# Token routing of the mixture of experts: dense gating, or scatter into capacity places and gather back

**Profiler page.** How to read it: one execution, slowest core, us unless ns; L and a number is a source line. 1 busy time by engine, 2 the same in 40 slices (tenths; PEclk the granted TensorE clock), 3 DMA queues, 4 the chain that set the end, 5 groups by cost and what they waited for, 6 DMA issues and landing times.

```text
span 2430.0 us, 38348 instructions
## 1 busy us (share of the span) xinstructions
PE 2038.2 (84%) x14066; PEld 897.6 (37%) x14066; DVE 1686.1 (69%) x3124; ACT 1538.0 (63%) x1937; POOL 882.0 (36%) x1362
## 2 busy tenths in 40 slices
PE   3662999926789999999999999999999999988651
PEld 2331666611223333333343333333433333333321
DVE  7667121236678888888878887888778888886456
ACT  2441323203567788888777877888788887768442
POOL 2542202012334444443444434444444444333331
PEclk9776999956999999999999999999999999989665
DMA  1000000032332334333333344332253334321100
GB/s 49 1 1 2 34 12 24 0 82 53 64 64 68 70 89 97 85 70 80 80 80 75 80 90 78 86 85 62 60 108 88 79 71 92 86 52 36 32 6 9
DMA packets 148642, 144.40 MB, mean 59 GB/s; under 512 B 30887, under 2 KB 136163, under 8 KB 148451
## 3 DMA queue, kind: packets, MB, share of 16 engines
q1 hardware_dynamic: 148463, 142.05, 26.3%
HBM read 79.01 MB, written 60.51 MB: 57 GB/s over the span
## 4 chain that ended last, share of the span: by engine, by line
PE 56%; DVE 14%; issue 4%; ACT 4%; POOL 1%; DMA 1%; SPq 0%; POOLq 0%; DVEq 0%; ACTq 0%
PE ps L1268 14%; PE ps L1232 7%; PE ps L1221 6%; DVE smax L1766 6%; PE ps L1346 6%; PE ps L1387 4%; PE ps L1378 4%; PE ps L1280 4%; ACT big L1501 2%; DVE rot L1782 2%; PE ps L1321 2%; PE ps L1305 2%; PE ps L1243 1%; PE ps L1255 1%; PE ps L1338 1%
## 5 line engine op out<-in xcount | busy, mean ns | idle before, releaser
L1501 ACT ACTIVATE big<-ps 128x1024 f32<-128x1024 f32 x960 | 955.6, 1026 | 264.6 <-PE ps L1232 246.0
L1766 DVE TENSOR_REDUCE smax<-ps 128x2 f32<-128x1024 f32 x768 | 921.7, 1221 | 271.7 <-PE ps L1221 265.9
L1268 PE MATMUL ps<-big,vaug 128*32 128x512 f32 x3072 | 414.1, 618 | 3.2 <-ACT big L1501 3.1
L1221 PE MATMUL ps<-k,q 49*128 49x512 bf16 x1536 | 294.9, 392 | 68.5 <-DVE smax L1766 34.5
L1232 PE MATMUL ps<-q,k 52*128 52x512 bf16 x1536 | 296.7, 389 | 11.9 <-DVE smax L1766 5.3
L1697 POOL CAST mparts<-smax 128x16 bf16<-128x16 f32 x96 | 19.4, 202 | 574.5 <-DVE smax L1766 574.5
L1221 PEld LDWEIGHTS ps<-k,q 49*128 49x128 bf16 x1536 | 72.9, 94 | 318.2 <-DVE smax L1766 106.3
L697 DVE SCALAR_TENSOR_TENSOR state<-ps,share,state 128x128 f32<-128x128 f32 x128 | 36.0, 344 | 196.0 <-PE ps L668 196.0
L1346 PE MATMUL ps<-xnT,w 128*128 128x512 f32 x288 | 167.5, 668 | 0.9 <-ACT xnT L1538 0.9
L685 ACT ACTIVATE big<-ps 128x512 f32<-128x512 f32 x128 | 76.5, 598 | 144.7 <-PE ps L659 144.7
L1773 DVE TENSOR_REDUCE maxima<-ps 128x8 f32<-128x616 f32 x192 | 144.6, 794 | 31.5 <-PE ps L1255 30.0
(11 more groups left out here) (290 smaller groups left out, 2982.2 us busy)
## 6 DMA issues: line engine op xcount, KB each, us to landing
q<-scratch_queries SPq DMA_DIRECT2D x48, 384.0 KB, 6.1
k<-scratch_keys SPq DMA_DIRECT2D x48, 384.0 KB
cq<-scratch_cross_queries SPq DMA_DIRECT2D x48, 384.0 KB, 5.9
scratch_queries<-rparts SPq DMA_DIRECT2D x24, 384.0 KB, 2.4
scratch_keys<-rparts SPq DMA_DIRECT2D x24, 384.0 KB, 2.6
scratch_cross_queries<-rparts SPq DMA_DIRECT2D x24, 384.0 KB, 2.5
scratch_queries<-rparts SPq DMA_DIRECT2D x24, 256.0 KB, 2.7
scratch_keys<-rparts SPq DMA_DIRECT2D x24, 256.0 KB, 3.2
```

The costliest lines, as they stand in the source:

```text
L1221: last = nc.tensor.matmul(out[:, u], m.q6[rows, v % 2, 2 * g + pr, qt * P:(qt + 1) * P], m.k6[rows, v % 2, 2 * g + pr, :], start=True, sto ...
L1268: last = nc.tensor.matmul(m.ps[32 * j:32 * j + 32, pv_bank, :], of_head(m.vaug, v % 2 * TB + kt, g, j), of_quad("self", q)[:, j, :], start ...
L1501: nc.scalar.activation(of_quad(kind, p // 2)[:, p % 2 * 2:p % 2 * 2 + 2, :], banks("exp" if kind == "self" else "cross exp", p), ACT.Exp, ...
L1766: nc.vector.tensor_reduce(m.smax[:, n % 2, qt, :, pr], banks("max", i), AX.X, ALU.max).then_inc(s_read["self"], 1)
```

**Timings so far.**

- time, median of 3 runs: 2422.79 us (2421.81 to 2427.86)
- span of the profiled execution: 2430.0 us
- its busy time: PE, DVE, ACT, POOL: 2038.2, 1686.1, 1538.0, 882.0 us
- granted TensorE clock, 220 to 245 us, 245 to 270, 270 to 360: 0.51, 0.94, 1.00
- PE busy in 245 to 270, 270 to 300, 300 to 330 us: 25.00, 30.00, 30.00 us

**Reference program.**

```python
def _moe_forward(x, w_g, c_fc, c_proj):
    B, T, D = x.shape
    N = B * T
    xf = x.reshape(N, D)
    logits = xf @ w_g
    topv, topi = jax.lax.top_k(logits, TOP_K)
    full = jnp.full_like(logits, NEG_INF)
    full = full.at[jnp.arange(N)[:, None], topi].set(topv)
    probs = jax.nn.softmax(full, axis=-1)
    capacity = int(TOP_K * CAP_FACTOR * N / N_EXP)
    capacity += capacity % 2
    mask = jax.nn.one_hot(jnp.swapaxes(topi, 0, 1), N_EXP, dtype=jnp.int32)
    rank = jnp.cumsum(mask.reshape(TOP_K * N, N_EXP), axis=0).reshape(TOP_K, N, N_EXP) - 1
    mask = mask * (rank < capacity)
    rank_sel = jnp.sum(mask * rank, axis=-1)
    wts = jnp.sum(mask * probs[None], axis=-1)
    cb = jnp.zeros((N, N_EXP, capacity), x.dtype)
    tok = jnp.arange(N)
    for k in range(TOP_K):
        cb = cb.at[tok, topi[:, k], rank_sel[k]].add(wts[k])
    sec_mask = (cb != 0).astype(x.dtype)
    exp_batches = jnp.einsum('nec,nd->ecd', sec_mask, xf)
    h = jax.nn.gelu(jnp.einsum('ecd,edh->ech', exp_batches, c_fc), approximate=False)
    exp_out = jnp.einsum('ech,ehd->ecd', h, c_proj)
    out = jnp.einsum('nec,ecd->nd', cb, exp_out)
    return out.reshape(B, T, D)
...
x = x + _L0_ffn_ref(_layernorm(x, axis=-1), L0_ffn_w_g, L0_ffn_c_fc, L0_ffn_c_proj)
```

**Patch.**

`route_tokens` and `some_experts` become one stage, `mixture`. VectorE works out a place for each of a token's two choices: row `e * 640 + rank` of a DRAM table `sent`, or a spare row behind the table where the rank is too high. GpSimd writes the normalised rows there by 32 indirect transfers, each of 128 rows of 512 bytes. When all have landed, each expert's 640 rows are loaded, turned by TensorE, copied by VectorE, run through both matmuls in two halves of 320 columns (up) and five tiles (down), copied and stored to the table `answers`. When all experts are stored, GpSimd fetches the rows back by 32 indirect transfers, and VectorE adds them with their gates to `x`. The table `sent` is cleared during the slot steps. The ranks over tiles are now summed on TensorE by extra matmuls, in place of VectorE's chain over 16 tiles. The fill of the layers' buffers is done once instead of twice.

```diff
 CAPACITY += CAPACITY % 2
+SLOT_TILES = CAPACITY // P
+SLOTS = EXPERTS * CAPACITY
...
+            chain.link(pool.iota(m.spare_rows[:].rearrange("p k t -> p (k t)"), [[P, TOP_K * T]], base=SLOTS, channel_multiplier=1))
+            chain.link(pool.tensor_copy(m.spare[:], m.spare_rows[:]))
...
+            zeros = m.kc6[:].rearrange("p b i n -> p (b i n)").bitcast(F32)
+            per = SLOTS * D // P // 5
+            clear = a["sent"][0:SLOTS].rearrange("(p r) d -> p (r d)", p=P)
+            for i in range(5):
+                sp.dma_start(clear[:, i * per:(i + 1) * per], zeros[:, 0:per]).then_inc(cleared, 16)
+            sp.wait_ge(cleared, 16 * 5)
...
-def route_tokens(nc, a, m, sem):
...
+def mixture(nc, a, m, sem, sent, fetched):
...
+    half = CAPACITY // 2
+
+    def slots(rows, e):
+
+        return rows[e * CAPACITY:(e + 1) * CAPACITY].rearrange("(p j) d -> p j d", j=SLOT_TILES)
...
+            def load_weights(e):
+                u = e % AT_ONCE
+                if e >= AT_ONCE:
+                    sp.wait_ge(o_ps, e - AT_ONCE + 1)
+                sp.dma_start(m.fc[:, u], a["c_fc"][e]).then_inc(w_in[u], 16)
+                sp.dma_start(m.proj[:, u], a["c_proj"][e]).then_inc(w_in[u], 16)
+
+            def load_tokens(e):
+                if e >= 2:
+                    sp.wait_ge(xe_ps, e - 1)
+                sp.dma_start(m.xe[:, e % 2], slots(a["sent"], e)).then_inc(x_in[e % 2], 16)
+
+            def store_rows(e):
+                sp.wait_ge(o_sb, e + 1)
+                sp.dma_start(slots(a["answers"], e), m.oe[:, e % 2]).then_inc(stored[e % 2], 16)
+
             sp.dma_start(m.wg[:], a["w_g"]).then_inc(wg_in, 16)
-            sp.wait_ge(wg_in, 16)
+            for e in range(AT_ONCE):
+                load_weights(e)
+            sp.wait_ge(sent, 16 * TOP_K * T)
+            for e in range(2):
+                load_tokens(e)
+            for e in range(EXPERTS):
+                if e + 2 < EXPERTS:
+                    load_tokens(e + 2)
+                store_rows(e)
+                if e + AT_ONCE < EXPERTS:
+                    load_weights(e + AT_ONCE)
 
         @block.tensor
         def _(pe):
+            def turn_tokens(e):
+                pe.wait_ge(x_in[e % 2], 16 * (e // 2 + 1))
+                if e:
+                    pe.wait_ge(xe_sb, e)
+                for j in range(SLOT_TILES):
+                    last = nc.tensor.transpose(m.ps[:, 6 + j // TB, j % TB * P:(j % TB + 1) * P], m.xe[:, e % 2, j, :], m.ident[:])
+                last.then_inc(xe_ps, 1)
+
+            def up(e):
+                pe.wait_ge(xe_sb, e + 1)
+                pe.wait_ge(w_in[e % AT_ONCE], 32 * (e // AT_ONCE + 1))
+                for c in range(CH):
+                    n = e * CH + c
+                    if n >= 2:
+                        pe.wait_ge(h_sb, n - 1)
+                    for i in range(2):
+                        last = nc.tensor.matmul(m.ps[:, n % 2 * 2 + i, 0:half], m.fc[:, e % AT_ONCE, c * P:(c + 1) * P],
+                                                m.xeT[:, e % 2, i * half:(i + 1) * half], start=True, stop=True)
+                    last.then_inc(h_ps, 1)
+
+            def down(e):
+                pe.wait_ge(h_sb, (e + 1) * CH)
+                if e:
+                    pe.wait_ge(o_sb, e)
+                for j in range(SLOT_TILES):
+                    for c in range(CH):
+                        last = nc.tensor.matmul(m.ps[:, 4 + j // TB, j % TB * P:(j % TB + 1) * P], m.he[e % 2][c][:, j * P:(j + 1) * P],
+                                                m.proj[:, e % AT_ONCE, c, :], start=(c == 0), stop=(c == CH - 1))
+                last.then_inc(o_ps, 1)
+
...
+            for k in range(TOP_K):
+                pe.wait_ge(chosen, k + 1)
+                nc.tensor.matmul(m.ps[:, 5 + k, 0:T * EXPERTS], m.tri[:], m.onehot_bf[:, k], start=True, stop=False)
+                for t in range(T if k else 0):
+                    nc.tensor.matmul(m.ps[:, 5 + k, 0:T * EXPERTS], m.ones[:], m.onehot_bf[:, 0, t:t + 1, :].to_broadcast(by_e),
+                                     start=False, stop=False)
+                for t in range(T - 1):
+                    last = nc.tensor.matmul(m.ps[:, 5 + k, (t + 1) * EXPERTS:T * EXPERTS], m.ones[:],
+                                            m.onehot_bf[:, k, t:t + 1, :].to_broadcast([P, T - 1 - t, EXPERTS]),
+                                            start=False, stop=(t == T - 2))
+                last.then_inc(counted, 1)
+
+            turn_tokens(0)
+            up(0)
+            for e in range(EXPERTS):
+                if e + 1 < EXPERTS:
+                    turn_tokens(e + 1)
+                    up(e + 1)
+                down(e)
...
+            act.wait_ge(gap, 1)
+            nc.scalar.activation(m.gates[:, 1, :], m.gates[:, 1, :], ACT.Exp).then_inc(expd, 1)
+            for e in range(EXPERTS):
+                if e >= 2:
+                    act.wait_ge(o_ps, e - 1)
+                for c in range(CH):
+                    n = e * CH + c
+                    act.wait_ge(h_ps, n + 1)
+                    nc.scalar.activation(m.he[e % 2][c].rearrange("p (i n) -> p i n", i=2), m.ps[:, n % 2 * 2:n % 2 * 2 + 2, 0:half],
...
+            for k in range(TOP_K):
+                pool.wait_ge(placed, k + 1)
+                for t in range(T):
+                    nc.gpsimd.indirect_dma_start(a["sent"], bass.IndirectOffsetOnAxis(ap=m.send_to[:, k, t:t + 1], axis=0),
+                                                 m.hat[:, t, :], None).then_inc(sent, 16)
...
+            for u in range(2):
+                pool.wait_ge(stored[u], 16 * (EXPERTS // 2))
+            for t in range(T):
+                for k in range(TOP_K):
+                    nc.gpsimd.indirect_dma_start(m.fetch[:, k, t, :], None, a["answers"],
+                                                 bass.IndirectOffsetOnAxis(ap=m.fetch_from[:, k, t:t + 1], axis=0)).then_inc(fetched[t // TB], 16)
...
+            def choose(k, scores):
...
+            def place(k):
+                nc.vector.tensor_scalar(base[:, k, :], best[:, k, :], -float(CAPACITY), float(EXPERTS * CAPACITY - 1), ALU.mult, ALU.add)
+                dve.wait_ge(counted, k + 1)
+                chain.link(nc.vector.tensor_tensor(pick[:], m.onehot[:, k], m.ps[:, 5 + k, 0:T * EXPERTS].rearrange("p (t e) -> p t e", e=EXPERTS),
+                                                   ALU.mult))
+                chain.link(nc.vector.tensor_reduce(r1[:, k, :], pick[:], AX.X, ALU.add))
+                nc.vector.tensor_scalar(keep[:, k, :], r1[:, k, :], float(CAPACITY) + 0.5, None, ALU.is_lt)
+                nc.vector.scalar_tensor_tensor(out=m.fetch_from[:, k, :], in0=r1[:, k, :], scalar=float(CAPACITY), in1=base[:, k, :],
+                                               op0=ALU.min, op1=ALU.add)
+                chain.link(nc.vector.tensor_tensor(r1[:, k, :], r1[:, k, :], base[:, k, :], ALU.add))
+                chain.link(nc.vector.tensor_tensor(r1[:, k, :], r1[:, k, :], m.spare[:, k, :], ALU.subtract))
+                chain.link(nc.vector.tensor_tensor(r1[:, k, :], r1[:, k, :], keep[:, k, :], ALU.mult))
+                nc.vector.tensor_tensor(m.send_to[:, k, :], r1[:, k, :], m.spare[:, k, :], ALU.add).then_inc(placed, 1)
+
+            def copy_tokens(e):
+                dve.wait_ge(xe_ps, e + 1)
+                if e >= 2:
+                    dve.wait_ge(h_ps, CH * (e - 1))
+                nc.vector.tensor_copy(m.xeT[:, e % 2, 0:TB * P], m.ps[:, 6, :])
+                nc.vector.tensor_copy(m.xeT[:, e % 2, TB * P:CAPACITY], m.ps[:, 7, 0:CAPACITY - TB * P]).then_inc(xe_sb, 1)
+
+            def copy_out(e):
+                dve.wait_ge(o_ps, e + 1)
+                if e >= 2:
+                    dve.wait_ge(stored[e % 2], 16 * (e // 2))
+                nc.vector.tensor_copy(m.oe[:, e % 2, 0:TB, :].rearrange("p j d -> p (j d)"), m.ps[:, 4, :])
+                nc.vector.tensor_copy(m.oe[:, e % 2, TB:SLOT_TILES, :].rearrange("p j d -> p (j d)"),
+                                      m.ps[:, 5, 0:CAPACITY - TB * P]).then_inc(o_sb, 1)
...
+            choose(0, lg[:])
+            chain.link(nc.vector.scalar_tensor_tensor(out=rest[:], in0=m.onehot[:, 0], scalar=-3e38, in1=lg[:], op0=ALU.mult, op1=ALU.add))
+            place(0)
+            choose(1, rest[:])
+            nc.vector.tensor_tensor(m.gates[:, 1, :], top[:, 1, :], top[:, 0, :], ALU.subtract).then_inc(gap, 1)
+            place(1)
+
+            dve.wait_ge(expd, 1)
+            chain.link(nc.vector.tensor_scalar(m.gates[:, 0, :], m.gates[:, 1, :], 1.0, None, ALU.add))
+            chain.link(nc.vector.reciprocal(m.gates[:, 0, :], m.gates[:, 0, :]))
+            chain.link(nc.vector.tensor_tensor(m.gates[:, 1, :], m.gates[:, 1, :], m.gates[:, 0, :], ALU.mult))
+            chain.link(nc.vector.tensor_tensor(m.gates[:], m.gates[:], keep[:], ALU.mult))
+
+            copy_tokens(0)
+            for e in range(EXPERTS):
```

(114 more changed lines are left out.)

**Effect.** The kernel now needs 3.2% less time.

The changed kernel took 2345.39 us in the median (2341.04 to 2350.48, 4 runs), the kernel before 2423.35 us (2421.81 to 2427.86, 4 runs): a ratio of 0.9676, 95% interval 0.9659 to 0.9692, or 78.0 us less. It is faster.

The account below looks back on a forecast made before the run. TensorE was taken to bound the experts; scatter, experts and fetch, with landings, slow clock and store, ended at 422 us against 484, 62 us earlier. Predicted 2360 us, range 2320 to 2410.

Parts of the forecast that it names:

- TensorE bounds the experts, and their time scales with rows: Expert matmuls: TensorE sets the time, 7.0 us for 512 rows, so 8.75 us for the two matmuls on 640 rows.
- turning and copy: Each expert: turning five token tiles and the copy behind them, which TensorE waits for, add an estimated 2 us.
- the slow start: Start of the experts: a slow clock costs 5 us, beside 86 us for the eight experts.
- Scatter and fetch stand on the path: Before and after the experts: 32 transfers each side are serial, put at 45 us for scatter and 45 for fetch.
- landing and first load: Between scatter and experts: landing of the scattered rows and the first load of tokens, put at 6 us.
- An indirect transfer holds GpSimd for 1.4 us: Scatter and fetch: an estimate, as no row prices it and 128 row addresses must be made; 45 us each side.
- the 227 us that were assumed: Start of the scatter: near 227 us, the first choice's place being ready about when the second choice is known.
- the last landing and adds: After the fetch: landing of the last rows and their adds into x, put at 5 us.
- The way to a slower kernel: Scatter and fetch: at 3 us each, 64 transfers take 192 us, kernel about 2463 us; chance of slower 0.08.
- the sum: From near 227 us: scatter 45, landing/load 6, slow clock 5, experts 86, store 3, fetch 45, landing/adds 5; ends at 422.
- Clearing the table: Slot steps: clearing runs under them and costs nothing.
- The layers were predicted as unchanged: Layers behind the changed stage: claimed unchanged, with no gain or loss there.

**Why the prediction was right, and which term was mis-sized.**

**The main cause.** The experts no longer compute rows that no token sent them. With each expert cut from 2,048 to 640 rows, and nothing else changed, the kernel before fell by 152.4 us (2268.14 against 2420.51). More than half of that is paid back, as moving the tokens to the experts and back is serial and stands on the path. From the logits to the first load of layer weights the kernel before took 275.3 us, the cut one 120.1 and the changed one 202.7, so 155.2 us were saved there and 82.6 given back, which leaves 72.6.

The 82.6 us are these. Up to the first work of the experts the changed kernel took 26.81 us more than the cut one: 38.9 for the scatter, less 12.1 by which everything else there is shorter. Shares of the 12.1 were not measured apart. The ranks no longer pass through two chains of 2.98 us each on VectorE, the weights, which cost the cut kernel 3.4 us, are there beforehand, and no new stage begins. The experts took 10.45 us more: turning and copying the tokens costs 8 x (10.86 - 8.80) = 16.48 us, less 6.03, most of it the 5.2 us for which TensorE of the cut kernel stands idle between its two turns of four experts. From the last expert result to the last add into `x` it was 43.55 us more, 46.69 against 3.14, and from there to the first load of layer weights 1.77 us.

**TensorE bounds the experts, and their time scales with rows: right.** 7.0 us for 512 rows, scaled to 8.75 us for 640, was measured at 8.80 us in the cut kernel. With turning and copy the prediction had 10.75 us for each expert; it was 10.86, of which TensorE waits 1.2 us for VectorE's copy. From the first turning to the last copy out it was 91.7 us, against 91 with the slow start.

**Scatter and fetch stand on the path: right.** Without the scatter, and with GpSimd's fills of the layers' buffers kept out of the way of the normalisation, the kernel took 2308.66 us beside 2349.01, 40.3 us less, and 38.8 us less between the logits and the first turning. The scatter, landing and first load took 44.9 us; the first 6.0 ran beside the placing of the second choice, as the prediction had it when it let the scatter start before that. With the fetch issued by SyncE as plain transfers the kernel took 2323.78 us beside 2345.39, though the same bytes moved.

**An indirect transfer holds GpSimd for 1.4 us: mis-sized.** It holds it for 1.27 us in the scatter (0.96 busy, 0.30 to the next) and 1.25 us in the fetch. The two took 40.6 and 39.8 us, not 45 and 45: 9.6 us of the miss. The scatter also started 0.8 us earlier than the 227 us that were assumed. The landing and first load took 4.4 us for 6, the last landing and adds 3.9 for 5. So the last result was in `x` at 409.5 us, where 422 was predicted: 74.8 us earlier than before, not 62. The way to a slower kernel, 3 us for each transfer, did not come.

**What the sum left out.** A barrier now stands between the last add and the layers' first normalisation; VectorE is idle 2.1 us there (1.0 us in the kernels without the scatter or with the plain fetch), so 73.05 of the 74.8 us reach the layers. Clearing the table was put at nothing, and the traces agree: the logits came at 220.91 us against 221.32. The layers were predicted as unchanged. Their instructions are, but not their span: 1921.1 us in the profiled execution, 1923.6 in another of the same kernel, 1933.4 in the kernel before, whose profiled execution was longer than all its timed runs. In medians the change gained 78.0 us in one comparison and 69.1 in the other, on either side of the 73.05 us that the first pair of profiles shows ahead of the layers. Whether the change moves the span of the layers at all is open: the kernel before has one profile, and the kernel with the plain fetch, at the same busy time of TensorE and the same granted clock of 0.93, was through its layers 6.1 us sooner.

**The time of one transfer, and the pace of many.** The Trainium skill, in "DMA: Bandwidth & Descriptors", section "Anatomy of one DMA — SWDGE (gpsimd) path", gives a transfer issued from GpSimd a fixed 2.0 us plus its bytes, mostly the wait for its receipt. The trace agrees nearly: median time to landing was 2.2 us in the scatter and 2.5 us in the fetch. These times overlap, however, and what adds up over 32 transfers is the 1.27 us. The Trainium skill, in "GPSIMD Engine Reference", section "8. Key points", names GpSimd as the only issuer for indirect transfers; no run here tried another.

**What to carry to other kernels.**

Where a dense computation with zero gates keeps TensorE full, price sparse routing as rows saved times the dense step, less two serial trips. Count the indirect transfers in a trip before their bytes: here 32 of 128 rows cost 40 us each way, though plain transfers of the same bytes on the way back needed 15 us of issue. When a trace says that a wait ended with a transfer, look at when the transfer was issued: of an 18.5 us wait the weights were worth 3.4. When an engine is relieved of work, look at what its later instructions now run beside.

**What the runs showed of the hardware.**

- An indirect transfer of 128 rows of 512 bytes started every 1.25 to 1.27 us on GpSimd, near the same for scatter to DRAM and gather from it (0.95 to 0.96 us busy, 0.30 us to the next); a plain one of the same size every 0.47 us on SyncE (15.05 us for 32).
- GpSimd's MEMSETs held up VectorE's TENSOR_SCALAR: 1.82 us in place of 0.17 for 16 elements, and 0.17 again once the MEMSETs came later. They did not hold up TENSOR_TENSOR (0.18 us beside a MEMSET), which read `rstd` for both inputs. The Trainium skill, in "SBUF — State Buffer", section "Who interferes with whom", has tensor_scalar among the operations that can take the pair of ports shared with GpSimd, with the other engine fully blocked, and says that one with two inputs in SBUF does not contend with a GpSimd instruction that only writes. The trace agrees with both.
- TensorE's clock differed between executions at the same work. The 32 gate matmuls took 3.92 or 6.83 us, as the clock was 1.00 during most of them or stayed at 0.50. The same layers took 1914.8 to 1927.3 us as TensorE was busy 1681.5 to 1695.2 us, and 1933.4 us in one profile with the busy time of the 1927.3, so the clock does not account for all of it. A difference of 10 us in 2,400 needs the stages compared one by one, not only the medians.
